# A linear-attention stage of a macaron block: the output projection one round later, statistics and inverse roots of two tiles at once, features behind the state reads

## The chip, the core and the metric

The kernel runs on one core of a Trainium2 chip. The engines of the core are named as the profile names them: PE (TensorE, matrix products; PEld is its loading of weights), DVE (VectorE), ACT (ScalarE), POOL (GpSimd) and SP (SyncE, here the engine that issues most transfers). They run side by side, each through its own list of instructions in order, and wait for one another by semaphores. The metric is the device time of one execution in microseconds (us); lower is better.

## What is computed

The input is 4096 rows (2 sequences of 2048) of 256 numbers in float32. Three blocks follow each other, each added to what it reads: half of a mixture-of-experts feed-forward, then linear attention with a second mixture of experts, then the same feed-forward again. The change lies in the attention alone:

```python
def phi(x):
    return jax.nn.elu(x) + 1.0
def attention(x, Wq, bq, Wk, bk, Wv, bv, Wg, bg, Wo, bo):
    q = phi(apply_rope(heads(x @ Wq + bq)))
    k = phi(apply_rope(heads(x @ Wk + bk)))
    v = heads(x @ Wv + bv)
    g = heads(jax.nn.sigmoid(x @ Wg + bg))
    ...
    def step(carry, inp):            # over chunks of 64 rows
        S, Z = carry
        qc, kc, vc, gc = inp
        S = S + jnp.einsum('bhtd,bhte->bhde', kc, vc)
        Z = Z + kc.sum(axis=2)
        num = jnp.einsum('bhtd,bhde->bhte', qc, S)
        den = jnp.einsum('bhtd,bhd->bht', qc, Z)[..., None] + 1e-06
        return ((S, Z), gc * (num / den))
    ...
    return out @ Wo + bo
```

There are 16 heads of 16 numbers. The rows are normalised (mean and variance of the row) before the attention, and the sum of input and attention is normalised again by its mean square for the router and the experts that follow.

## The kernel before, in words

**The stage.** `attention` works on tiles of 128 rows, 32 of them, taken alternately from the two sequences: tile r even is from the first, odd from the second. Every tile goes through some 25 steps. The order of each engine is written by hand: `rounds` takes a list of pairs (lag, step), and in round n an engine does, in the order of its list, every step for the tile n - lag. With 32 tiles and the largest lag 12 there are 44 rounds. The rounds with every step in them are 12 to 31. Below, "even" and "odd" rounds are meant by n.

**One tile's way.** DVE makes the statistics of the row (`stat`: bn_stats, then bn_aggr), POOL the inverse root and the shift from them (`root`: add epsilon, power -0.5, multiply), ACT normalises (`norm`), PE transposes (`turn_a`), ACT and DVE split the result in a rounded part and a rest (`split_at`, `split_low`), PE makes queries and keys (`project_qk`) and values and gates (`project_vg`), each as products of three passes. ACT copies queries and keys out (`copy_qk`), DVE and POOL rotate them (both steps are called `rotate`; POOL's is three tensor_tensor), ACT makes exponential and positive part (`exp_rot`), DVE the features (`feature`, writes ma_phi). PE adds the chunks to the state (`chunks`), DVE reads the state out (`state0`, `state1`), PE makes the numerators (`numerators`, writes ma_ps_num; it is transposed queries, `turn_q` and `copy_qt`, times state), DVE divides (`divide`: four instructions, the last writes ma_o). PE transposes that (`turn_o`), ACT and DVE split it (`copy_ot`, `split_o`), PE makes the output projection (`project_o`, six products into ma_ps_o), DVE adds it to the row (`add_out`), POOL adds the input to it (`residual`) and SP stores it. The second norm has `sum_squares` and `normalise_h` on ACT and `row_roots` on POOL, which already takes two tiles at once, then `turn_h`, `copy_ht`, `score` and `keep_score` for the router.

**Shared space.** Transposed output and output projection lie in the two halves of one accumulation bank, ma_ps_o. `turn_o` of tile r therefore waits for `add_out` of tile r-1, and `divide` of r for its own o.

**The names in the trace** leave out numbers: ma_x_all stands for x_all and x2_all, ma_v for v1, ma_root for root2. ma_w_lo is the rest part of the weights, which DVE makes once, in round 1 (`weights_low`, two instructions).

## Time and profile before

| | us |
|---|---|
| median of 3 runs | 2378.57 (2375.07 to 2379.89) |
| the profiled execution | 2372.61 |
| its span in the trace | 2370.8 |
| PE busy | 2214.9 (93%) |
| DVE busy | 1680.5 (71%) |
| ACT busy | 902.3 (38%) |
| POOL busy | 884.7 (37%) |

The attention stage reaches from 783 to 1037 us of the span, 254 us or 11% of it. What stands before and behind it is not touched. The busy shares of the table are of the whole span; within the stage they are quite different, and the views to read are those of the stage: busy time of each engine in stretches of 20 us, and the timelines of single engines, where the sign of a bound engine is that each instruction starts where the one before it ends.

### The profile page before, as it was taken

The numbers are of one execution on the slowest core, as the hardware profiler recorded it, in microseconds if no ns is written. First come the engines' busy times: TensorE is split into PE (matmuls) and PEld (weight loads), VectorE is DVE, ScalarE is ACT, GpSimd is POOL, SyncE is SP. The second block draws the span as 40 slices with busy tenths as digits, with TensorE's granted clock in tenths as the row PEclk, the third lists the DMA queues.
The fourth block names the chain that finished last, engine by engine and source line by source line (L and its number), as shares of the span: only waits on it lengthen the run. The fifth ranks groups of instructions, "written<-read, shape, count | busy, mean of one in ns | idle before, by whom it ended". The sixth has DMA issues, their size and how long they took to land. (4 is left out here: it accounts for less than half of the span.)

```text
span 2370.8 us, 38149 instructions
## 1 busy us (share of the span) xinstructions
PE 2214.9 (93%) x13596; PEld 1931.6 (81%) x13596; DVE 1680.5 (71%) x3681; ACT 902.3 (38%) x1673; POOL 884.7 (37%) x920
## 2 busy tenths in 40 slices
PE   6998999999999699947999999968998999999998
PEld 5887888888889477736889999967887888888887
DVE  5785777777777588865766666645776777777775
ACT  5221333333333477722333333335222333333332
POOL 4201233333322589813524444434201333232332
PEclk9998999999999799968999999989998999999999
DMA  5003455355443411113424444443013445444442
GB/s 181 28 28 115 117 126 135 110 141 127 118 134 79 124 59 41 39 51 83 87 51 85 84 86 86 66 106 103 32 36 119 134 111 145 126 119 129 127 134 45
DMA packets 154108, 228.05 MB, mean 96 GB/s; under 512 B 33344, under 2 KB 104512, under 8 KB 153920
## 3 DMA queue, kind: packets, MB, share of 16 engines
q1 hardware_dynamic: 103664, 158.42, 21.5%
q0 software_dynamic: 39936, 55.93, 13.6%
q10 hardware_dynamic: 10320, 11.27, 1.4%
q8 instruction: 109, 1.79, 0.3%
q14 instruction: 79, 0.65, 0.1%
HBM read 171.16 MB, written 54.39 MB: 95 GB/s over the span
## 5 line engine op out<-in xcount | busy, mean ns | idle before, releaser
L1184 ACT ACTIVATE me_act_f<-me_in,me_bias 128x512 f32<-128x512 f32 (+1 forms) x192 | 119.2, 621 | 298.0 <-PE me_in L142 295.5
L1184 ACT ACTIVATE f2e_silu<-f2e_in,f2e_bias 128x512 f32<-128x512 f32 (+1 forms) x136 | 90.3, 664 | 340.5 <-PE f2e_in L142 293.1
L1184 ACT ACTIVATE f1e_silu<-f1e_in,f1e_bias 128x512 f32<-128x512 f32 (+1 forms) x136 | 90.3, 664 | 339.9 <-PE f1e_in L142 291.7
L140 PE MATMUL f2e_in<-f2e_xt_hi,f2e_w_hi 128*128 128x512 f32 (+1 forms) x544 | 208.5, 383 | 4.0 <-DVE f2e_xt_lo L1252 2.3
L140 PE MATMUL f1e_in<-f1e_xt_hi,f1e_w_hi 128*128 128x512 f32 (+1 forms) x544 | 208.5, 383 | 3.9 <-DVE f1e_xt_lo L1252 2.3
L142 PE MATMUL f1e_in<-f1e_xt_hi,f1e_w_lo 128*128 128x512 f32 (+1 forms) x544 | 207.8, 382 | 0.0
L142 PE MATMUL f2e_in<-f2e_xt_hi,f2e_w_lo 128*128 128x512 f32 (+1 forms) x544 | 207.7, 382 | 0.0
L141 PE MATMUL f1e_in<-f1e_xt_lo,f1e_w_hi 128*128 128x512 f32 (+1 forms) x544 | 207.4, 381 | 0.0
L141 PE MATMUL f2e_in<-f2e_xt_lo,f2e_w_hi 128*128 128x512 f32 (+1 forms) x544 | 207.1, 381 | 0.0
L140 PE MATMUL me_down<-me_w_hi,me_act_hi 128*128 128x256 f32 x640 | 184.0, 288 | 0.0
L141 PE MATMUL me_down<-me_w_lo,me_act_hi 128*128 128x256 f32 x640 | 180.2, 282 | 0.0
L142 PE MATMUL me_down<-me_w_hi,me_act_lo 128*128 128x256 f32 x640 | 179.8, 281 | 0.0
L1290 DVE SCALAR_TENSOR_TENSOR f1e_act_f<-f1e_in,f1e_bias,f1e_silu 128x512 f32<-128x512 f32 (+1 forms) x136 | 97.7, 719 | 107.6 <-ACT f1e_silu L1184 81.8
L1290 DVE SCALAR_TENSOR_TENSOR f2e_act_f<-f2e_in,f2e_bias,f2e_silu 128x512 f32<-128x512 f32 (+1 forms) x136 | 97.7, 718 | 107.4 <-ACT f2e_silu L1184 82.5
L1293 DVE CAST me_act_hi<-me_act_f 128x512 fp32r<-128x512 f32 (+1 forms) x192 | 74.4, 388 | 128.7 <-ACT me_act_f L1184 122.5
L1039 POOL DMA_INDIRECT after_moe<-me_out,me_sid x78 | 128.5, 1647 | 84.4 <-DVE me_out L1306 62.9
L1039 POOL DMA_INDIRECT after_ffn<-f1e_out,f1e_sid x62 | 99.5, 1604 | 146.1 <-DVE f1e_out L1306 132.1
L1039 POOL DMA_INDIRECT out<-f2e_out,f2e_sid x62 | 99.4, 1604 | 146.2 <-DVE f2e_out L1306 132.2
L140 PE MATMUL me_in<-me_xt_hi,me_w_hi 128*128 128x512 f32 (+1 forms) x384 | 138.6, 361 | 10.2 <-DVE me_act_lo L1294 8.3
L140 PE MATMUL f2e_down<-f2e_w_hi,f2e_act_hi 128*128 128x256 f32 x512 | 147.3, 288 | 0.8 <-DVE f2e_act_lo L1294 0.5
L140 PE MATMUL f1e_down<-f1e_w_hi,f1e_act_hi 128*128 128x256 f32 x512 | 147.3, 288 | 0.8 <-DVE f1e_act_lo L1294 0.5
L142 PE MATMUL f1e_down<-f1e_w_hi,f1e_act_lo 128*128 128x256 f32 x512 | 144.2, 282 | 0.0
(459 smaller groups left out, 7001.0 us busy)
## 6 DMA issues: line engine op xcount, KB each, us to landing
f_raw<-in_ffn_w SPq DMA_DIRECT2D x256, 384.0 KB, 3.6
m_raw<-in_moe_w SPq DMA_DIRECT2D x64, 256.0 KB, 2.9
f1s_x_all<-in_x SPq DMA_DIRECT2D x8, 512.0 KB, 7.4
after_ffn<-f1s_out SPq DMA_DIRECT2D x8, 512.0 KB, 2.9
after_moe<-ma_x_all SPq DMA_DIRECT2D x32, 128.0 KB, 1.7
m_h<-ma_h SPq DMA_DIRECT2D x32, 128.0 KB, 1.7
f2s_x_all<-after_moe SPq DMA_DIRECT2D x8, 512.0 KB, 7.9
out<-f2s_out SPq DMA_DIRECT2D x8, 512.0 KB, 3.1
```

What stands on the lines that cost most here:

```text
L140: pe.matmul(out, lh, rh, start=first, stop=False, skip_group_check=True)
L141: pe.matmul(out, lh, rl, start=False, stop=False, skip_group_check=True)
L142: return pe.matmul(out, ll, rh, start=False, stop=last, skip_group_check=True)
L1039: pool.indirect_dma_start(out=acc, out_offset=bass.IndirectOffsetOnAxis(ap=sid[:, j:j + 1], axis=0), in_=out_tile(e, b, j), in_offset=None ...
L1184: act.activation(dst[:, st % 2, 0:n], ps_in[st % 2][0][:, 0:n], func, bias=bias[:, b, f:f + 1]).then_inc(silu_done, 1)
L1290: own.step(dve.scalar_tensor_tensor(act_n, ps_in[st % 2][1][:, 0:n], bias[:, b, F_T + f:F_T + f + 1], silu[:, st % 2, 0:n], ALU.add, ALU.m ...
L1293: own.step(dve.tensor_copy(hi_n, act_n))
```

## The change

Four things are done.

- `project_o` (PE) goes from lag 7 and the end of the list to lag 8 and the third place: behind `score` and `turn_q` and ahead of `numerators`. Its products for a tile therefore follow in the next round, with only `score` and `turn_q` between where they stood and where they stand.
- `stat` and `root` become `stats_of_pair` and `roots`. Both do tiles r and r+1 in even rounds and nothing in odd ones. DVE does two bn_stats and then two bn_aggr. POOL does four instructions for the two tiles (negated mean and epsilon of two numbers a row, power and product of four) instead of three for each. `roots` has lag 0 where `root` had lag 1, so both tiles are done a round before `norm` needs the first. The rings of the small tiles go from 2 to 4, and the ring checks look four tiles back.
- The pair of statistics stands first in DVE's list, ahead of `add_out`.
- `feature` (DVE) goes behind `state1` and `state0`, where it stood ahead of them.

PE across the border of two full rounds, before (ma_ps_vg are values and gates, ma_ps_o the output projection, the two rows on ma_ps_qs `score` and `turn_q`):

```order
L142 MATMUL ma_ps_vg<-ma_w_hi,ma_at_lo 128x512
L140 MATMUL ma_ps_o<-ma_wo_hi,ma_ot_hi 128x256
L141 MATMUL ma_ps_o<-ma_wo_lo,ma_ot_hi 128x256
L142 MATMUL ma_ps_o<-ma_wo_hi,ma_ot_lo 128x256
...
L1612 MATMUL ma_ps_qs<-ma_router,ma_ht 128x8 x2
L1657 MATMUL ma_ps_qs<-ma_ident,ma_phi 128x128 x2
L1692 MATMUL ma_ps_num<-ma_state,ma_qt 64x136 x4
L1647 MATMUL ma_state<-ma_v1,ma_phi 128x136 x4
```

and the same place now:

```order
L142 MATMUL ma_ps_vg<-ma_w_hi,ma_at_lo 128x512
L1616 MATMUL ma_ps_qs<-ma_router,ma_ht 128x8 x2
L1661 MATMUL ma_ps_qs<-ma_ident,ma_phi 128x128 x2
L140 MATMUL ma_ps_o<-ma_wo_hi,ma_ot_hi 128x256
L141 MATMUL ma_ps_o<-ma_wo_lo,ma_ot_hi 128x256
L142 MATMUL ma_ps_o<-ma_wo_hi,ma_ot_lo 128x256
...
L1696 MATMUL ma_ps_num<-ma_state,ma_qt 64x136 x4
L1651 MATMUL ma_state<-ma_v1,ma_phi 128x136 x4
```

The six products of the output projection are moved behind two short steps and stay ahead of the numerators.

POOL, an even round, before (L1582 and L1584 are `row_roots`, L1543 to L1547 `root`, L1575 `residual`, L1553 `add_bo`, L1565 and L1571 the rotation):

```order
L1582 TENSOR_SCALAR ma_root2<-ma_sums 128x2
L1584 TENSOR_TENSOR ma_root2<-ma_root2,ma_neg_half 128x2
L1543 TENSOR_SCALAR ma_mv<-ma_mv 128x1
L1545 TENSOR_TENSOR ma_rs<-ma_mv,ma_neg_half 128x2
L1547 TENSOR_SCALAR ma_shift<-ma_rs,ma_mv 128x2
L1575 TENSOR_TENSOR ma_x_all<-ma_x_all,ma_x2_all 128x256
L1553 TENSOR_TENSOR ma_x2_all<-ma_x2_all,ma_bo 128x256
L1565 TENSOR_TENSOR ma_rot_b<-ma_qk,ma_rope 128x32x8 x2
L1571 TENSOR_TENSOR ma_rot<-ma_rot_a,ma_rot_b 128x512
```

and now:

```order
L1586 TENSOR_SCALAR ma_root2<-ma_sums 128x2
L1588 TENSOR_TENSOR ma_root2<-ma_root2,ma_neg_half 128x2
L1545 TENSOR_SCALAR ma_neg_mean<-ma_mv 128x2
L1546 TENSOR_SCALAR ma_mv<-ma_mv 128x2
L1548 TENSOR_TENSOR ma_rs<-ma_mv,ma_neg_half 128x4
L1550 TENSOR_TENSOR ma_shift<-ma_rs,ma_neg_mean 128x4
L1579 TENSOR_TENSOR ma_x_all<-ma_x_all,ma_x2_all 128x256
L1557 TENSOR_TENSOR ma_x2_all<-ma_x2_all,ma_bo 128x256
L1569 TENSOR_TENSOR ma_rot_b<-ma_qk,ma_rope 128x32x8 x2
```

The odd round before has L1543 to L1547 as well and no L1582 and L1584; now it begins with `residual`. Two odd and even instances of three instructions have become one of four.

DVE at the start of the stage, before:

```order
L1826 CAST ma_pick<-ma_pick_f 128x128
L1833 BN_STATS ma_stats<-ma_x_all 128x6
L1837 BN_AGGR ma_mv<-ma_stats 128x2
L1939 SCALAR_TENSOR_TENSOR ma_w_lo<-ma_w_raw,ma_scale,ma_w_hi 128x1024 x2
L1833 BN_STATS ma_stats<-ma_x_all 128x6
L1837 BN_AGGR ma_mv<-ma_stats 128x2
```

and now:

```order
L1830 CAST ma_pick<-ma_pick_f 128x128
L1839 BN_STATS ma_stats<-ma_x_all 128x6 x2
L1844 BN_AGGR ma_mv<-ma_stats 128x2 x2
L1946 SCALAR_TENSOR_TENSOR ma_w_lo<-ma_w_raw,ma_scale,ma_w_hi 128x1024 x2
L1839 BN_STATS ma_stats<-ma_x_all 128x6 x2
```

The statistics of tile 1 stand ahead of the two weight instructions, where they stood behind them.

The diff:

```diff
--- before.py
+++ after.py
@@ -1433,9 +1433,9 @@
         sums, root2 = s.sb("sums", [P, T]), s.sb("root2", [P, T])
         h, ht = s.sb("h", [P, H_RING, D]), s.sb("ht", [P, 2, K, P])
         router_raw, router = s.sb("router_raw", [P, K, MOE_E]), s.sb("router", [P, K, MOE_E])
-        neg_half = s.sb("neg_half", [P, 2])
-        stats, mv = s.sb("stats", [P, 2, 6]), s.sb("mv", [P, 2, 4])
-        rs, shift = s.sb("rs", [P, 2, 2]), s.sb("shift", [P, 2, 2])
+        neg_half = s.sb("neg_half", [P, 2, 2])
+        stats, mv = s.sb("stats", [P, 4, 6]), s.sb("mv", [P, 4, 4])
+        rs, shift, neg_mean = s.sb("rs", [P, 4, 2]), s.sb("shift", [P, 4, 2]), s.sb("neg_mean", [P, 4])
         a = s.sb("a", [P, 2, D])
         at_hi, at_lo = s.sb("at_hi", [P, 2, K * P], F32R), s.sb("at_lo", [P, 2, K * P], F32R)
         qk, rot_a, rot_b, rot, er, pos_part = (
@@ -1535,16 +1535,20 @@
             pool.memset(neg_half[:], -0.5).then_inc(own_pow, 1)
             pool.wait_ge(own_pow, 1)
 
-            def root(r):
-                u = r % 2
-                pool.wait_ge(stat_done, r + 1)
-                if r >= 2:
-                    pool.wait_ge(a_done, r - 1)
-                pool.tensor_scalar(mv[:, u, 2:3], mv[:, u, 1:2], EPS, None, ALU.add).then_inc(own_var, 1)
-                pool.wait_ge(own_var, r + 1)
-                pool.tensor_tensor(rs[:, u], mv[:, u, 1:3], neg_half[:], ALU.pow).then_inc(own_pow, 1)
-                pool.wait_ge(own_pow, r + 2)
-                pool.tensor_scalar(shift[:, u], rs[:, u], mv[:, u, 0:1], -1.0, ALU.mult, ALU.mult).then_inc(rs_done, 1)
+            def roots(r):
+
+                if r % 2 == 0:
+                    pair = slice(r % 4, r % 4 + 2)
+                    pool.wait_ge(stat_done, r + 2)
+                    if r >= 4:
+                        pool.wait_ge(a_done, r - 2)
+                    pool.tensor_scalar(neg_mean[:, pair], mv[:, pair, 0], -1.0, None, ALU.mult)
+                    pool.tensor_scalar(mv[:, pair, 2], mv[:, pair, 1], EPS, None, ALU.add).then_inc(own_var, 1)
+                    pool.wait_ge(own_var, r // 2 + 1)
+                    pool.tensor_tensor(rs[:, pair], mv[:, pair, 1:3], neg_half[:], ALU.pow).then_inc(own_pow, 1)
+                    pool.wait_ge(own_pow, r // 2 + 2)
+                    pool.tensor_tensor(shift[:, pair], rs[:, pair], neg_mean[:, pair].unsqueeze(2).to_broadcast([P, 2, 2]),
+                                       ALU.mult).then_inc(rs_done, 1)
 
             def add_bo(r):
                 if r == 0:
@@ -1581,9 +1585,9 @@
                     pool.wait_ge(sum_done, r + 2)
                     pool.tensor_scalar(root2[:, pair], sums[:, pair], 1.0 / D, None, ALU.mult).then_inc(own_mean, 1)
                     pool.wait_ge(own_mean, r // 2 + 1)
-                    pool.tensor_tensor(root2[:, pair], root2[:, pair], neg_half[:], ALU.pow).then_inc(root2_done, 1)
-
-            rounds([(10, row_roots), (1, root), (8, residual), (2, add_bo), (3, rotate)])
+                    pool.tensor_tensor(root2[:, pair], root2[:, pair], neg_half[:, 0], ALU.pow).then_inc(root2_done, 1)
+
+            rounds([(10, row_roots), (0, roots), (8, residual), (2, add_bo), (3, rotate)])
 
         @block.tensor
         def _(pe):
@@ -1710,8 +1714,8 @@
                                   [x[:, k, :] for x in (wo_hi, wo_lo)], k == 0, k == K - 1)
                 ins.then_inc(wo_done, 1)
 
-            rounds([(12, score), (6, turn_q), (7, numerators), (5, chunks), (6, last_chunk), (3, project_qk), (7, turn_o),
-                    (11, turn_h), (2, turn_a), (3, project_vg), (7, project_o)])
+            rounds([(12, score), (6, turn_q), (8, project_o), (7, numerators), (5, chunks), (6, last_chunk), (3, project_qk),
+                    (7, turn_o), (11, turn_h), (2, turn_a), (3, project_vg)])
 
         @block.scalar
         def _(act):
@@ -1729,12 +1733,12 @@
                 act.copy(bias_rows[:], bias[:, QK]).then_inc(rows_rounded, 1)
 
             def norm(r):
-                u = r % 2
-                act.wait_ge(rs_done, r + 1)
+                u, q = r % 2, r % 4
+                act.wait_ge(rs_done, r // 2 + 1)
                 if r >= 2:
                     act.wait_ge(a_turned, r - 1)
-                act.activation(x2_all[:, tile(r)], x_all[:, tile(r)], ACT.Identity, bias=shift[:, u, 1:2], scale=rs[:, u, 1:2])
-                act.activation(a[:, u], x_all[:, tile(r)], ACT.Identity, bias=shift[:, u, 0:1], scale=rs[:, u, 0:1]
+                act.activation(x2_all[:, tile(r)], x_all[:, tile(r)], ACT.Identity, bias=shift[:, q, 1:2], scale=rs[:, q, 1:2])
+                act.activation(a[:, u], x_all[:, tile(r)], ACT.Identity, bias=shift[:, q, 0:1], scale=rs[:, q, 0:1]
                                ).then_inc(a_done, 1)
 
             def split_at(r):
@@ -1825,16 +1829,19 @@
             dve.wait_ge(own_ones, 2)
             dve.tensor_copy(pick[:], pick_f[:]).then_inc(pick_done, 1)
 
-            def stat(r):
-                u = r % 2
-                dve.wait_ge(loaded(r), 16)
-                if r >= 2:
-                    dve.wait_ge(stat_done, r - 1)
-                dve.bn_stats(stats[:, u], x_all[:, tile(r)]).then_inc(stats_done, 1)
-                wait_apart(dve, stats_done, r + 1)
-                if r >= 2:
-                    wait_apart(dve, a_done, r - 1)
-                dve.bn_aggr(mv[:, u, 0:2], stats[:, u]).then_inc(stat_done, 1)
+            def stats_of_pair(r):
+
+                if r % 2 == 0:
+                    if r >= 4:
+                        dve.wait_ge(stat_done, r - 2)
+                    for i in (r, r + 1):
+                        dve.wait_ge(loaded(i), 16)
+                        dve.bn_stats(stats[:, i % 4], x_all[:, tile(i)]).then_inc(stats_done, 1)
+                    wait_apart(dve, stats_done, r + 2)
+                    if r >= 4:
+                        wait_apart(dve, a_done, r - 2)
+                    for i in (r, r + 1):
+                        dve.bn_aggr(mv[:, i % 4, 0:2], stats[:, i % 4]).then_inc(stat_done, 1)
 
             def split_low(r):
                 dve.wait_ge(at_hi_done, r + 1)
@@ -1939,8 +1946,8 @@
                     dve.scalar_tensor_tensor(w_lo[:, k], w_raw[:, k], scale[:, k:k + 1], as_f32(w_hi[:, k]), ALU.mult,
                                              ALU.subtract).then_inc(w_lo_done, 1)
 
-            rounds([(8, add_out), (0, stat), (7, divide), (4, feature), (6, state1), (5, state0), (3, rotate), (7, split_o),
-                    (2, split_low), (3, add_vg_bias)], after=(1, weights_low))
+            rounds([(0, stats_of_pair), (8, add_out), (7, divide), (6, state1), (5, state0), (4, feature), (3, rotate),
+                    (7, split_o), (2, split_low), (3, add_vg_bias)], after=(1, weights_low))
 
 
 def attention_and_moe(nc, tag, x_in, acc, w, consts, last):
```

## Rows read from the trace of the kernel before

**Rows 1.** Stretch of the stage: us, busy (x count) per engine, PE clock, DMA share, GB/s
```profile
940.00:960.00 20.00, 19.59 (x139) 15.51 (x139) 17.30 (x46) 15.33 (x44) 18.87 (x28) 1.00 0.14 46
```

**Rows 2.** Timeline of POOL over two rounds: start us, us, engine, line, operation, [idle before]
```profile
881.24 0.24 POOL L1582 TENSOR_SCALAR ma_root<-ma_sums 128x2 f32<-128x2 f32 x1
...
882.53 0.74 POOL L1543 TENSOR_SCALAR ma_mv<-ma_mv 128x1 f32<-128x1 f32 x1
...
884.41 0.74 POOL L1575 TENSOR_TENSOR ma_x_all<-ma_x_all 128x256 f32<-128x256 f32 x1
...
888.64 0.28 POOL L1543 TENSOR_SCALAR ma_mv<-ma_mv 128x1 f32<-128x1 f32 x1
...
890.57 0.74 POOL L1575 TENSOR_TENSOR ma_x_all<-ma_x_all 128x256 f32<-128x256 f32 x1
...
894.69 0.24 POOL L1582 TENSOR_SCALAR ma_root<-ma_sums 128x2 f32<-128x2 f32 x1
```

**Rows 3.** Timeline of PE, one round and the two ends of the steady stretch
```profile
854.63 0.50 PE L1637 MATMUL ma_ps_qk<-ma_bias_rows,ma_pick 128*128 128x512 f32 x1
...
892.15 0.39 PE L140 MATMUL ma_ps_o<-ma_wo_hi,ma_ot_hi 128*128 128x256 f32 x1 [0.17 <-DVE ma_ot_lo L1918]
...
892.97 0.51 PE L1612 MATMUL ma_ps_qs<-ma_router,ma_ht 128*128 128x8 f32 x4
...
896.70 0.38 PE L1701 MATMUL ma_ps_o<-ma_ident,ma_o 128*128 128x128 f32 x2
...
899.47 0.51 PE L1612 MATMUL ma_ps_qs<-ma_router,ma_ht 128*128 128x8 f32 x4
...
1002.89 0.50 PE L1637 MATMUL ma_ps_qk<-ma_bias_rows,ma_pick 128*128 128x512 f32 x1
```

**Rows 4.** Timeline of POOL in the first front: the four-element form of the same statistics
```profile
10.20 0.24 POOL L308 TENSOR_SCALAR f1s_neg_mean<-f1s_mv 128x4 f32<-128x4 f32 x1
...
10.82 1.04 POOL L310 TENSOR_TENSOR f1s_rstd<-f1s_var_eps,f1s_neg_half 128x4 f32<-128x4 f32 x1
...
11.94 0.20 POOL L311 TENSOR_TENSOR f1s_shift<-f1s_neg_mean,f1s_rstd 128x4 f32<-128x4 f32 x1
```

**Rows 5.** Start of the stage: issues, DVE, POOL, PE; the last is from the DMA view
```profile
784.04 0.80 SPq L1506 DMA_DIRECT2D ma_x_all<-after_ffn  x2
...
789.85 2.45 DVE L1939 SCALAR_TENSOR_TENSOR ma_w_lo<-ma_w_raw,ma_scale,ma_w_hi 128x1024 fp32r<-128x1024 f32 x2
...
791.29 1.61 POOL L1545 TENSOR_TENSOR ma_rs<-ma_mv,ma_neg_half 128x2 f32<-128x2 f32 x1
...
796.93 0.77 PE L1637 MATMUL ma_ps_qk<-ma_bias_rows,ma_pick 128*128 128x512 f32 x1 [1.73 <-DVE ma_bias_rows L1933]
...
ma_x_all<-after_ffn SPq DMA_DIRECT2D x1, 128.0 KB, 6.9
```

**Rows 6.** Timeline of PE at the first output projection
```profile
821.75 0.44 PE L1701 MATMUL ma_ps_o<-ma_ident,ma_o 128*128 128x128 f32 x2 [0.59 <-DVE ma_o L1910]
...
825.95 0.39 PE L140 MATMUL ma_ps_o<-ma_wo_hi,ma_ot_hi 128*128 128x256 f32 x1 [2.14 <-DVE ma_ot_lo L1918]
```

**Rows 7.** Last rounds of the stage: timeline of ACT and PE
```profile
1016.31 0.38 ACT L1803 COPY ma_ht<-ma_ps_ah 128x256 f32<-128x256 f32 x1
...
1017.74 0.51 PE L1612 MATMUL ma_ps_qs<-ma_router,ma_ht 128*128 128x8 f32 x4
...
1018.45 0.69 PE L1692 MATMUL ma_ps_num<-ma_state,ma_qt 128*64 128x136 f32 x8
```

**Rows 8.** Timeline of DVE in the middle of the stage
```profile
882.50 0.69 DVE L1877 SCALAR_TENSOR_TENSOR ma_phi<-ma_er,ma_pos_part 128x512 f32<-128x512 f32 x1
...
887.98 0.87 DVE L1905 SCALAR_TENSOR_TENSOR ma_div<-ma_tanh,ma_den 128x256 f32<-128x256 f32 x1
...
894.43 0.17 DVE L1900 TENSOR_SCALAR ma_den<-ma_ps_num 128x16 f32<-128x16 f32 x1
...
895.39 0.42 DVE L1910 TENSOR_TENSOR ma_o<-ma_ps_num,ma_div 128x256 f32<-128x256 f32 x1
```

## Prediction

> **What bounds the kernel now.** Only the attention stage is touched, so I read the busy time in stretches of 20 us first. In the middle of the stage [rows 1] PE is busy 19.59 of 20 us, POOL 18.87, DVE 17.30, ACT 15.33, at the full PE clock. Two engines are nearly full, and a busy share cannot say which sets the pace. So I read the timelines of single engines over two rounds (an even and an odd one, since `row_roots` runs in even rounds only). On POOL every instruction starts within 0.1 us of the end of the one before, and the pattern repeats after 894.69 - 881.24 = 13.45 us [rows 2]. On PE the round that starts with the scores at 892.97 has no wait and takes 899.47 - 892.97 = 6.50 us, while the round before it waits for the rest part of the output's transpose [rows 3]. Two rounds of PE without waits are 13.0 us. From the first to the last row on ma_bias_rows [rows 3] 22 rounds pass in 1002.89 - 854.63 = 148.26 us, 6.74 each, or 13.48 a pair: POOL's figure. So POOL sets the pace, and PE is 0.45 us a pair behind it. That 0.45 is nearly all that a faster POOL can bring in the middle of the stage.
>
> **POOL, per pair of rounds.** Removed: two `root` of three instructions, 884.41 - 882.53 = 1.88 and 890.57 - 888.64 = 1.93 us, together 3.81 [rows 2]. Added: one group of four instructions. Its power and product of four numbers a row and two smaller ones are in the trace already, in the first front: from 10.20 to 11.94 + 0.20, which is 1.94 us [rows 4]. POOL's pair becomes 13.45 - 3.81 + 1.94 = 11.6 us. Part of the removed time was not work. The addition of epsilon took 0.74 us where DVE was writing the features beside it (882.50 to 883.19) and 0.28 where it was not [rows 2, 8], so some 0.46 a time is blocking, which will now fall on other POOL instructions. There are two features and two quotients a pair; with 0.46 for two or three of them POOL comes to 12.5 to 13.0. I take 12.6, below PE's 13.0. The Trainium skill, "SBUF — State Buffer", section "SBUF: two separate sides", says that GpSimd and a VectorE instruction with two SBUF inputs hold a shared port pair exclusively, and the later one waits for the whole instruction of the other; by that rule the pair could lose more than I take, and this rival is priced below from rows.
>
> **PE, the middle of the stage.** The move of `project_o` keeps PE's work. What was late before, the rest part of ma_ps_o [rows 3], is then needed 0.7 us later, since `score` and `turn_q` come first. What is late next is the quotient: `turn_o` stands 896.70 - 892.97 = 3.73 us into a round before and some 0.7 us (six products) later now, at 4.4. I lay out an even round with PE never waiting. DVE ends its last round 0.9 us into PE's, makes the statistics (two bn_stats and two bn_aggr; estimate 1.3 us, from some 0.4 for each instruction of 256 numbers a row, as in [rows 8], and 0.2 for each small one), adds the output (0.4, less the overlap) and starts the quotient at 2.6. From ma_den to the end of ma_o are 895.39 + 0.42 - 894.43 = 1.38 us [rows 8], so o is there at 4.0, 0.4 before it is wanted. In an odd round there are no statistics, DVE waits for the numerators (2.1) and is done at 3.5, 0.9 ahead. The features come 1 us or more after POOL's rotation is ready, and PE wants them a round later; state reads ahead of them cost nothing. The idle DVE time (2.7 of 20 us, rows 1) covers the rest. So PE goes to 6.50 where nothing slips. The transposes now stand on both sides of the six products, which the trace does not show: bound 0 to 0.1 us a round. I take 6.55 instead of 6.74: 22 x 0.19 = **-4.2 us**, with ends 22 x 0.24 = -5.3 and 0.
>
> **The start of the stage.** Here the change adds a wait. The first two tiles of the input are issued from 784.04 on, two transfers in 0.80 us, and the second needs 6.9 us to land [rows 5], so it is there at about 791.35. Before, DVE began the weights' rest part at 789.85, right behind the statistics of tile 0 (2.45 us, two instructions) [rows 5]. Now DVE stands at the statistics of tile 1 until 791.35, ends them at 792.3 (one long and two small ones behind the landing) and makes the weights from 792.3 to 794.7. Queued behind that wait on DVE are the weights' rest part and everything after; waiting for it are POOL's roots of tile 0, then ACT's `norm`, PE's first transpose and, 4.0 us behind POOL's power (791.29 + 1.61 = 792.90), the first queries and keys at 796.93 [rows 5]. The power of tile 0 took 1.61 us beside the weights instead of 0.7, so it was blocked to their end. Now POOL's first two small ones and the power are beside the weights in the same way: power free at 794.7 or, if epsilon is blocked too, 795.0, and done 1.04 later [rows 4], at 795.8 to 796.0 instead of 792.90. That is **+2.9 us**, range +1.5 (if POOL gets between the two weight instructions) to +3.3. PE has nothing else to do meanwhile, so it all counts.
>
> **First output projection.** PE waits 0.59 us for the first o and 2.14 for its rest part [rows 6]. Round 7 is odd, so the statistics (by the same estimate 0.6 us) no longer stand ahead of the first quotient, and the state reads go ahead of features that wait for ACT anyway. Both waits become shorter, by 0.6 and some 0.5, and `turn_q` fills 0.3 of what is left: **-1.1 us**, -0.5 to -1.6. The four rounds before every step runs have PE waits of 0.1 to 0.2 for the same rest part: **-0.3**.
>
> **Last rounds.** From round 36 on PE waits for the split of o, makes the projection, then `score`, `turn_q` and the numerators: 1018.45 - 1017.74 = 0.71 us lie between projection and numerators [rows 7]. Now they lie ahead of the projection. But the score needs ACT's copy of the transposed h, which starts at 1016.31 and takes 0.38 [rows 7], so the projection starts up to 0.5 us later than at present. 0.2 to 0.3 are left, four times, and a little at round 35: **-1.2 us**, -0.3 to -1.8.
>
> **Sum.** -4.2 + 2.9 - 1.1 - 0.3 - 1.2 = -3.9 us. Against the profiled execution (2372.61, of which 2370.8 are the span) that is 2368.7. The runs have a median of 2378.57, 6 us above the profiled one; from that median I get **2374.7 us**, 0.16% less.
>
> **Rivals.**
> *A shorter start and a full pace.* POOL's first instructions get between the two weight instructions (+1.5) and PE reaches 6.50 (-5.3): -5.3 + 1.5 - 1.1 - 0.3 - 1.2 = -6.4, so 2372.2. For it speaks that the epsilon of tile 0 did get through beside the weights; against it that the power did not.
> *POOL stays the bound.* If features and quotients block it at each of the four meetings by the 0.46 to 0.6 seen, the pair is 11.6 + 1.8 = 13.4 and the middle brings nothing: +2.9 - 1.1 - 0.3 - 1.2 = +0.3 or, with 0.1 a pair, -0.8: 2377.8. For it speaks that a quotient and a POOL instruction did lengthen each other (0.87 instead of 0.42 [rows 8]); against it that this happened three times a pair at most while POOL had no gap at all.
> *The quotient comes late behind the paired statistics; this one ends slower.* In even rounds the quotient has a margin of 0.4 us. POOL's power of four (1.04 us [rows 4]) now runs at about 3.3 into the round, the quotient at 3.1. If the power and the `residual` behind it (0.74 [rows 2]) hold the quotient, o is 1.0 to 1.8 late and PE waits x = 0.6 to 1.4 a pair. The middle is then 11 x (x - 0.48), and with the rest (+0.3) the kernel is slower than before from x = 0.45 on, and by over 0.2% from x = 0.9. At x = 1.0: 11 x 0.52 + 0.3 = +6.0, 2384.6. The rule of the skill named above would allow it, if POOL's instructions win each time. Against it: in the trace the quotient is lengthened by 0.45 at most, every second round.
> *The moves are not what they seem.* The order is written by hand and the listing shows each move where the diff has it, so I give this nothing.
>
> **Chances.** A measurement of this kernel tells about 0.2% (4.8 us) from no change. The forecast gets 0.50, and its own range, -6 to -2, lies a third beyond -4.8: 0.18 faster, 0.32 same. The shorter start gets 0.22, faster. POOL as the bound gets 0.18, same. The late quotient gets 0.10, slower. Together faster 0.40, same 0.50, slower 0.10. The range goes from the lower ends together (-5.3 + 1.5 - 1.6 - 0.5 - 1.8 = -7.7, 2370.9) to the case of POOL as the bound with a start of +3.3 and a small gain at the end (+1.9, 2380.5).
>
> **What would show it.** In the trace of after, the first row on ma_bias_rows should stand 2.9 us later than at present, the 22 rounds between the same two tiles should take 144 us and not 148, POOL should have gaps before its rotation (waiting for ACT's copy of queries and keys), and PE should have no wait at the output projection in full rounds. If PE waits for ma_o in even rounds, the third rival is at work; if POOL has still no gap, the second. The forecast is wrong as a whole if the PE round itself grows, by the products standing between two transposes, by more than 0.1 us.

## Result and the profile after

| | before | after |
|---|---|---|
| median, us | 2376.21 (2368.62 to 2379.95, 20 runs) | 2369.36 (2364.68 to 2377.27, 20 runs) |
| ratio of the means, 95% interval | | 0.9974 (0.9965 to 0.9983) |
| profiled execution, us | 2372.61 | 2364.68 |
| its span | 2370.8 | 2362.5 |

The change makes the kernel 0.26% faster by this comparison. Both kernels were run again later, side by side: medians of 2374.70 and 2371.66, ratio 0.9989 (0.9978 to 0.9999), 0.11% faster. In us the two comparisons are -6.2 (-8.3 to -4.0) and -2.6 (-5.2 to -0.2). The forecast said -3.9 and 2374.7. The median of 2369.36 lies 1.5 us under the lower end of the range, 2370.9. The forecast started from 2378.57 for the kernel before, the median of its first three runs; with twenty runs it has 2376.21.

The spans of the two profiles differ by 8.3 us, and that is more than the change does in its stage. I cut each trace at landmarks of the stage: its first instruction on DVE, the first row on ma_bias_rows, the same row of tiles 5, 9 and 31, the last `turn_o`, and the first DVE instruction of the experts behind the stage. "2nd" is another execution of the same kernel, the runs c2 and c1 below.

| us | before | before, 2nd | after | after, 2nd | forecast of the difference |
|---|---|---|---|---|---|
| start of the stage to tile 0 | 13.94 | 14.63 | 16.67 | 16.38 | +2.9 |
| tile 0 to 5 | 32.95 | 32.35 | 31.98 | 31.35 | -1.1 |
| tile 5 to 9 | 24.75 | 24.77 | 24.81 | 25.22 | -0.3 |
| tile 9 to 31 (22 rounds) | 148.26 | 148.27 | 141.98 | 141.97 | -4.2 |
| tile 31 to the last `turn_o` | 22.53 | 25.90 | 22.92 | 23.70 | -1.2, with the next row |
| from there to the experts | 13.21 | 14.31 | 14.68 | 14.69 | |
| the stage | 255.64 | 260.23 | 253.04 | 253.31 | -3.9 |
| unchanged code behind it | 1332.17 | 1330.13 | 1327.14 | 1330.35 | 0 |

The middle repeats to 0.01 us; the last rounds differ by 4.5 us between two executions of the kernel before. The unchanged code behind the stage differs by up to 7.6 us over the fifteen profiles of this study (1327.1 to 1334.7, with no order by kernel). Of the 8.3 us between the first two spans only 255.64 - 253.04 = 2.6 lie in the stage; 5.0 lie behind it and 0.7 ahead of it, in code that was not changed. By the means of two profiles each the stage gave 257.9 - 253.2 = 4.8 us.

**The middle.** Of the stretch that answers [rows 1] the page of after says:

```profile
940.00:960.00 20.00, 20.00 (x145) 16.77 (x144) 17.85 (x50) 15.74 (x44) 17.18 (x26) 1.00 0.12 41
```

PE is busy all the time (20.00 of 20 us, 19.59 before), and POOL has gone from 18.87 to 17.18. The timeline of PE over a round, against [rows 3]:

```profile
898.27 0.51 PE L1616 MATMUL ma_ps_qs<-ma_router,ma_ht 128*128 128x8 f32 x4
...
898.80 0.37 PE L140 MATMUL ma_ps_o<-ma_wo_hi,ma_ot_hi 128*128 128x256 f32 x1
...
902.68 0.38 PE L1705 MATMUL ma_ps_o<-ma_ident,ma_o 128*128 128x128 f32 x2
...
904.72 0.51 PE L1616 MATMUL ma_ps_qs<-ma_router,ma_ht 128*128 128x8 f32 x4
```

A round takes 904.72 - 898.27 = 6.45 us, even and odd alike, and no row of PE in the 22 rounds shows idle time. The projection stands right behind `turn_q` and waits for nothing. The timeline of POOL, against [rows 2]:

```profile
893.51 0.23 POOL L1586 TENSOR_SCALAR ma_root<-ma_sums 128x2 f32<-128x2 f32 x1
893.82 0.71 POOL L1588 TENSOR_TENSOR ma_root<-ma_root,ma_neg_half 128x2 f32<-128x2 f32 x1
894.51 0.22 POOL L1545 TENSOR_SCALAR ma_neg_mean<-ma_mv 128x2 f32<-128x2 f32 x1
894.79 0.27 POOL L1546 TENSOR_SCALAR ma_mv<-ma_mv 128x2 f32<-128x2 f32 x1
895.14 1.02 POOL L1548 TENSOR_TENSOR ma_rs<-ma_mv,ma_neg_half 128x4 f32<-128x4 f32 x1
896.25 0.55 POOL L1550 TENSOR_TENSOR ma_shift<-ma_rs,ma_neg_mean 128x4 f32<-128x4 f32 x1
...
901.58 0.92 POOL L1557 TENSOR_TENSOR ma_x_all<-ma_x_all,ma_bo 128x256 f32<-128x256 f32 x1
903.54 1.42 POOL L1569 TENSOR_TENSOR ma_rot_b<-ma_qk,ma_rope 128x256 f32<-128x256 f32 x2 [1.04 <-ACT ma_qk L1754]
...
906.40 0.22 POOL L1586 TENSOR_SCALAR ma_root<-ma_sums 128x2 f32<-128x2 f32 x1
```

The four paired instructions take 896.75 - 894.51 = 2.24 us where two `root` took 3.81. In front of its rotation POOL now waits 1.04 us for ACT's copy of queries and keys, once a pair, in the odd round; that is the sign named in the prediction. The pair lasts 906.40 - 893.51 = 12.89 us, PE's two rounds, so without this wait POOL would need 11.85 and not the 12.6 of the prediction. The second quotient of the pair still meets a POOL instruction (0.97 instead of 0.43 us, answering [rows 8]), without harm:

```profile
900.92 0.97 DVE L1912 SCALAR_TENSOR_TENSOR ma_div<-ma_tanh,ma_den 128x256 f32<-128x256 f32 x1
...
907.47 0.43 DVE L1912 SCALAR_TENSOR_TENSOR ma_div<-ma_tanh,ma_den 128x256 f32<-128x256 f32 x1
```

**The start**, against [rows 5], in the timelines of DVE, POOL, ACT and PE:

```profile
790.70 0.43 DVE L1839 BATCH_NORM_STATS2 ma_stats<-ma_x_all 128x6 f32<-128x256 f32 x1 [1.80 <-DMA ma_x_all<-after_ffn]
...
791.40 2.45 DVE L1946 SCALAR_TENSOR_TENSOR ma_w_lo<-ma_w_raw,ma_scale,ma_w_hi 128x1024 fp32r<-128x1024 f32 x2
```

```profile
792.80 1.13 POOL L1546 TENSOR_SCALAR ma_mv<-ma_mv 128x2 f32<-128x2 f32 x1
794.02 1.06 POOL L1548 TENSOR_TENSOR ma_rs<-ma_mv,ma_neg_half 128x4 f32<-128x4 f32 x1
```

```profile
795.40 0.60 ACT L1740 ACTIVATE ma_x_all<-ma_x_all,ma_shift,ma_rs 128x256 f32<-128x256 f32 x1 [6.21 <-POOL ma_shift L1550]
```

```profile
798.99 0.77 PE L1641 MATMUL ma_ps_qk<-ma_bias_rows,ma_pick 128*128 128x512 f32 x1 [1.69 <-DVE ma_bias_rows L1940]
```

DVE waits 1.80 us for the landing of tile 1, with tile 0 long there; the weights' rest part, and POOL's epsilon beside it (1.13 instead of 0.27 us), start that much later, and everything to the first queries follows.

### The profile page after: what moved, and what is told of

It is laid out like the page before. It is cut to its first block and busy times, and to the rows that moved or that the text cites. A ratio compares the mean times of both kernels' runs of the same rounds, so it can differ in the third digit from the quotient of the medians.

```text
span 2362.5 us, 38053 instructions
## 1 busy us (share of the span) xinstructions
PE 2207.7 (93%) x13596; PEld 1932.6 (82%) x13596; DVE 1676.7 (71%) x3681; ACT 896.5 (38%) x1673; POOL 865.6 (37%) x888
## 3 DMA queue, kind: packets, MB, share of 16 engines
q0 software_dynamic: 39936, 55.93, 13.7%
## 5 line engine op out<-in xcount | busy, mean ns | idle before, releaser
L140 PE MATMUL f2e_down<-f2e_w_hi,f2e_act_hi 128*128 128x256 f32 x512 | 147.5, 288 | 0.8 <-DVE f2e_act_lo L1294 0.5
L140 PE MATMUL f1e_down<-f1e_w_hi,f1e_act_hi 128*128 128x256 f32 x512 | 147.5, 288 | 0.8 <-DVE f1e_act_lo L1294 0.5
```

The source lines that it names most:

```text
L140: pe.matmul(out, lh, rh, start=first, stop=False, skip_group_check=True)
```

## Experiments

All are compared with the kernel before, run on the same chip in the same session; the sessions were on different chips (e1 to e4 on one, c1 and e6 to e8 on a second, e5 and e9 on a third, c2 to c4 on a fourth). Timed results are given as the median in us and as the ratio to the kernel before. "Pairs" stands for `stats_of_pair` and `roots`. "Start", "middle" and "last part" are the first row, the fourth row and the sum of the fifth and sixth rows of the table above.

**e1, the pairs alone.** The orders of before, with the paired steps in place of the single ones:

```diff
-            rounds([(8, add_out), (0, stat), (7, divide), (4, feature), (6, state1), (5, state0), (3, rotate), (7, split_o),
+            rounds([(8, add_out), (0, stats_of_pair), (7, divide), (4, feature), (6, state1), (5, state0), (3, rotate), (7, split_o),
```

> The kernel before with one part of the change: statistics and roots of two tiles at once (POOL's four instructions a pair instead of six, rings of 4). Output projection, features and the place of the statistics behind add_out stand as before. Theory (POOL set the pace): the 22 rounds between the ma_bias_rows products of tiles 9 and 31, 148.3 us before and 142.0 after the change, come to 143 to 146 here, POOL shows gaps before its rotation, the first queries and keys come 2.7 us later than before from the start of the stage, and the time is 0 to 3 us below before. Rival (the place of the projection gave the gain, since PE waited for ma_ot_lo): the 22 rounds stay at 147 or more, and with the later start the kernel is 1.5 to 3 us slower than before.

Measured: start 16.57, middle 142.09, from tile 31 to the experts 41.6 us; timed 2376.11 against 2374.35, ratio 1.0007 (0.9996 to 1.0017). The pairs alone bring the whole gain of the middle, 6.2 us, which is more than was expected (143 to 146), and alone cost the start. The timed result is no gain at all, where 0 to 3 us had been expected. In the profiled execution the start takes 2.6 us of the gain and the last part 5.8, both against the first profile of before, whose last part is the shortest of the eleven without idle products (below). Most of this last part fell at half the granted clock, as the stretches show (columns as in [rows 1]); whether that is so in the other eleven executions of e1 no profile shows, so the missing gain is explained for one execution alone:

```profile
1010.00:1016.00 6.00, 5.22 (x32) 3.81 (x31) 2.82 (x8) 1.97 (x7) 1.00 (x2) 0.54 0.13 45
1016.00:1022.00 6.00, 5.57 (x27) 4.16 (x26) 2.18 (x7) 0.97 (x5) 0.72 (x1) 0.50 0.13 44
```

0.50 is 1.2 GHz, 1.00 is 2.4.

**e2, the projection's place alone** (PE's list of after, the rest of before):

```diff
-            rounds([(12, score), (6, turn_q), (7, numerators), ...
-                    (11, turn_h), (2, turn_a), (3, project_vg), (7, project_o)])
+            rounds([(12, score), (6, turn_q), (8, project_o), (7, numerators), ...
+                    (7, turn_o), (11, turn_h), (2, turn_a), (3, project_vg)])
```

> The kernel before with the output projection one round later, nothing else changed. Theory (POOL set the pace): the 22 rounds stay at 147.5 to 148.5 us, PE's wait goes from the projection to some other place, the time is 0 to 1.5 us below before. Rival (the projection's place gives the gain): 22 rounds in 142 to 144 us, time 4 to 6 us below before.

Measured: 2368.96, ratio 0.9976 (0.9967 to 0.9986); start 14.10, middle 145.04. The theory's 147.5 to 148.5 failed, and the rival's 142 to 144 was not reached either.

**e3, the features' place alone** (DVE's list with `feature` behind `state0`):

```diff
-            ... (7, divide), (4, feature), (6, state1), (5, state0), (3, rotate), ...
+            ... (7, divide), (6, state1), (5, state0), (4, feature), (3, rotate), ...
```

> The kernel before with the features behind the two state reads, nothing else changed. Theory: nothing in the middle of the stage, since POOL is full (22 rounds 147.5 to 148.5 us); the first quotient's transpose rest comes some 0.3 us earlier; time within 1 us of before. Rival (PE waited for ma_ot_lo because DVE stood waiting for the exponential ahead of the state reads): 22 rounds 145 to 147 us, 1.5 to 3 us faster.

Measured: 2372.35, ratio 0.9993 (0.9984 to 1.0001); start 14.64, middle 145.33. The theory failed here too; both numbers fit the rival, so its cause has to be told from POOL's by the timelines. In both e2 and e3 POOL has the instructions of before and no gap, and still its pair is shorter. From e2's timeline of POOL:

```profile
894.20 0.24 POOL L1582 TENSOR_SCALAR ma_root<-ma_sums 128x2 f32<-128x2 f32 x1
...
895.38 0.23 POOL L1543 TENSOR_SCALAR ma_mv<-ma_mv 128x1 f32<-128x1 f32 x1
895.70 1.03 POOL L1545 TENSOR_TENSOR ma_rs<-ma_mv,ma_neg_half 128x2 f32<-128x2 f32 x1
...
907.36 0.23 POOL L1582 TENSOR_SCALAR ma_root<-ma_sums 128x2 f32<-128x2 f32 x1
```

The pair is 907.36 - 894.20 = 13.16 instead of 13.45. In the even round epsilon takes 0.23 where it took 0.74 [rows 2], and the power, now beside the features, 1.03 where it took 0.72. The Trainium skill, "SBUF — State Buffer", section "SBUF: two separate sides", calls the shared ports an exclusive lock for whole instructions; that fits, since the loss of an instruction is then the rest of the other one, and moves with the phase between the two lists. In four meetings of a POOL instruction with a feature that had started before it, the feature had 0.66, 0.45, 0.47 and 0.57 us left (before, e2, e9, c4) and the POOL instruction lasted 0.51, 0.31, 0.32 and 0.43 longer than alone: each time the rest less 0.15.

The same can be summed over a pair. For every instruction of POOL but the first two of the rotation, "extra" is what it lasts beyond its shortest form in these traces (0.23 for the mean of squares and for epsilon in even rounds, 0.28 for epsilon in odd ones, 0.71 and 0.72 for the powers, 0.27 for the shift, 0.74 and 0.73 for the two additions, 1.27 for the last step of the rotation); means over nine pairs of the middle, us:

| | pair | extra | pair without extra | lengthened most |
|---|---|---|---|---|
| before | 13.46 | 1.22 | 12.24 | epsilon, shift |
| e2 | 13.18 | 0.93 | 12.25 | power, shift |
| e3 | 13.22 | 0.98 | 12.24 | power, shift or `residual` |
| e7 (below) | 12.99 | 0.74 | 12.25 | `residual`, power of `row_roots` |
| e9, slow (below) | 13.32 | 1.06 | 12.26 | power, shift |
| c4 (e9 again) | 13.00 | 0.74 | 12.26 | `residual`, power of `row_roots` |

In all six POOL has no gap over these pairs, and what is left without the extra is the same to 0.02 us. So each move, worthless in the forecast, takes 3 us off the middle by itself, and what it takes off is POOL's blocked time. That answers e3's rival: PE's wait for ma_ot_lo is gone there, but POOL still has no gap, and its blocked time accounts for the whole difference.

**e7, both moves, single statistics** (the edits of e2 and e3 together).

> The kernel before with the output projection one round later and the features behind the state reads; statistics and roots one by one as before. Each of the two alone took 3 us from the middle (145.0 and 145.3 instead of 148.3) although POOL had the same instructions and no gap. Theory (what changed is only how much of POOL's time is blocked by DVE's features and quotients; POOL still sets the pace): the two don't add up, 143.5 to 145.5 us in the middle with POOL without gaps, no loss at the start (14 us to the first product on ma_bias_rows), time 4 to 6 us below before, as good as the whole change. Rival (PE was waiting on its own loop with DVE, and the two relieve it one after the other): middle at 142 to 142.5, POOL with gaps, 7 us or more below before.

Measured: 2368.17 against 2374.70, ratio 0.9964 (0.9951 to 0.9978); start 15.16, middle 142.91, the pair 13.00 = two rounds of PE at 6.50. Neither forecast holds: the middle is shorter than the theory's 143.5 to 145.5, and POOL has none of the rival's gaps. PE waits for nothing and POOL has no gap: without any pairing of the statistics both are full, and the middle is at PE's own pace.

**e5, POOL relieved alone.** Before, with the bias added on 8 of 256 columns; the output lacks the bias elsewhere:

```diff
-                pool.tensor_tensor(x2_all[:, tile(r)], x2_all[:, tile(r)], bo[:], ALU.add).then_inc(xtb_done, 1)
+                pool.tensor_tensor(x2_all[:, tile(r), 0:8], x2_all[:, tile(r), 0:8], bo[:, 0:8], ALU.add).then_inc(xtb_done, 1)
```

> The kernel before, with one thing taken from POOL: the addition of the output bias (add_bo) covers 8 of its 256 columns in every round, so the output lacks the bias elsewhere. The order of every engine, the single statistics and the features stay as before. The addition takes 0.74 us of a round before, so POOL loses some 1.3 us of its 13.45 a pair, about what the paired roots take from it. Theory (POOL's pace is all that held the middle): the 22 rounds take 141.9 to 142.5 us, POOL gets gaps in front of its rotation, and PE waits for nothing but, briefly, the rest part of the output's transpose. Rival (only the paired statistics on DVE, or the moves, bring a full PE): the 22 rounds stay above 144.5. On the open point of PE's round (6.50 us without waits before, 6.45 after, from 512-column products that follow one another by 0.234 and 0.229 us): if PE runs them at the shorter pitch whenever it is the bound, the pitch is 0.229 here too; if it belongs to the paired roots themselves, it stays 0.234.

Measured: middle 143.16, 6.51 a round, 0.7 us over the end of what was expected and 5.1 less than before; one run, 2367.94. POOL has its gap, in every second round:

```profile
896.46 0.20 POOL L1553 TENSOR_TENSOR ma_x_all<-ma_x_all,ma_bo 128x8 f32<-128x8 f32 x1
...
903.25 1.44 POOL L1565 TENSOR_TENSOR ma_rot_b<-ma_qk,ma_rope 128x256 f32<-128x256 f32 x2 [0.76 <-ACT ma_qk L1750]
```

So the orders of before, on PE and DVE, allow PE its full pace; POOL's time was all that stood in the way, and PE shows no wait in the 22 rounds. The 512-column products follow one another by 0.234 us, as in before, and not by 0.229: the short pitch is not what PE does whenever it is the bound.

**e4, after with tiles 0 and 1 one by one**, all others in pairs (the semaphore counts shift by one with it):

```diff
+                if r < 2:
+                    dve.wait_ge(loaded(r), 16)
+                    dve.bn_stats(stats[:, r], x_all[:, tile(r)]).then_inc(stats_done, 1)
+                    wait_apart(dve, stats_done, r + 1)
+                    dve.bn_aggr(mv[:, r, 0:2], stats[:, r]).then_inc(stat_done, 1)
-                if r % 2 == 0:
+                elif r % 2 == 0:
```

> The changed kernel, but tiles 0 and 1 go one by one as before the change: statistics of tile 0, weights' rest part, statistics of tile 1, and POOL's roots of tile 0 alone first. Theory (the paired start costs 2.7 us and all of it counts): the first product on ma_bias_rows stands 13.9 us behind the first memset of the stage instead of 16.7, the 22 rounds stay at 142.0, and the kernel is 2 to 3 us faster than the changed one, 8 to 9 us below before. Rival (the later start is made up in the ramp, by clock or by waits that would come anyway): within 1 us of the changed kernel.

Measured: start 14.79 instead of 16.67, middle 141.97; timed 2370.82, ratio 0.9986 (0.9976 to 0.9995). DVE makes tile 0's statistics and goes on to the weights at once:

```profile
792.56 0.18 DVE L1845 BATCH_NORM_AGGREGATE ma_mv<-ma_stats 128x2 f32<-128x6 f32 x1
792.66 2.45 DVE L1958 SCALAR_TENSOR_TENSOR ma_w_lo<-ma_w_raw,ma_scale,ma_w_hi 128x1024 fp32r<-128x1024 f32 x2
```

Eleven profiles with single first statistics have starts of 13.7 to 15.2, mean 14.54; four with pairs 16.38 to 16.67, mean 16.51. The pair costs 2.0 us there. The timed gain of 2 to 3 us over the changed kernel is not shown: 0.9986 lies between the 0.9974 and the 0.9989 of the changed kernel, and the 8 to 9 us below before are 3.3.

**c1, after again.**

> The changed kernel once more, so that the three variants beside it are compared on the same chip. Expected from its first runs: 4 to 8 us below before; middle 22 rounds in 142.0 us; first product on ma_bias_rows 16.7 us behind the first memset. In its first trace PE's clock fell in rounds 36 and 38 of the last rounds and from the last transpose on; if that is chance, the length of the last part (from the last product on ma_bias_rows to the experts' first DVE instruction, 37.6 us there, 35.7 before the change) differs by 1 to 4 us here.

Measured: 2371.66 and the ratio 0.9989 given above, and the fourth column of the stage table. The start and the middle repeat to 0.3 and 0.01 us, the unchanged code behind the stage is 3.2 us longer. The expected 4 to 8 us below before are 2.6, and the last part is 0.8 us longer than in the first profile, not 1 to 4. Both intervals lie below 1, the second barely, so there is a gain, and the mean of the two comparisons puts it at 0.2%.

**e6, after with idle products in the last rounds.** Five products a round from round 36 on, into a bank that nothing reads any more:

```diff
+            def keep_busy(count):
+                def step(r):
+                    if r == T - 8:
+                        pe.wait_ge(v1_done, T)
+                    if r >= T - 8:
+                        for _ in range(count):
+                            pe.matmul(ps_vg[:], pick[:], bias_rows[:], start=True, stop=True, skip_group_check=True)
+                return step
-                    (7, turn_o), (11, turn_h), (2, turn_a), (3, project_vg)])
+                    (12, keep_busy(3)), (7, turn_o), (11, turn_h), (12, keep_busy(2)), (2, turn_a), (3, project_vg)])
```

> The changed kernel with extra products in the last eight rounds, where PE waits for the others: three of 512 columns before each output transpose and two behind each transpose of h, into a bank that nobody reads any more. Theory (the last rounds lose because PE's clock falls to half while it waits): granted clock 1.00 to the end of the stage, the last part 31 to 34 us instead of 37.6, and the kernel 3 to 6 us faster than the changed one. Rival (the last rounds are set by ACT and DVE and the clock hardly counts there): last part 36 us or more, time within 1.5 us of the changed kernel.

Measured: 2366.91, ratio 0.9962 (0.9949 to 0.9976), but in the profile 37.8 us from tile 31 to the experts, no less than after's 37.6. The timed gain over c1 (4.7 us by the medians) is not found in this profile's stage, so what it is due to is not shown by it. The clock tells why the stage gained nothing. It was 0.81 and 0.76 in the stretches 1004 to 1008 and 1008 to 1012 and 1.00 from 1012 to 1036, and the first idle product runs at 1010.56: the dip came before. The changed kernel has the same dip (0.82 and 0.76) and falls again only from 1020 on (0.52), when its last `turn_o` starts (1020.68). From there to the experts the clock does not matter: 14.66 us in e6 at 1.00, 14.68 in after at 0.50. The dip itself is in both.

**e8, e4 with the idle products.**

> The changed kernel with the first two tiles one by one and with the extra products of the last eight rounds. Theory (start and last rounds are independent losses): middle 142.0, start 14.0 to 14.8, last part 31 to 34; 10 to 13 us below before, and 5 to 8 us below the changed kernel. Rival (one of the two is made up elsewhere): not better than the better one of the two alone.

Measured: 2366.99, ratio 0.9961 (0.9948 to 0.9974); start 14.87, middle 141.97, last part 36.3, a stage of 249.28. Against e4 (37.8 for the last part) the idle products bring 1.5 us here, all of it ahead of the last `turn_o` (21.60 against 23.09). The last part is longer than the expected 31 to 34, and the ratio makes 9.3 us below before, where 10 to 13 had been expected.

The same two stretches of the last rounds, of after and then of e8:

```profile
1016.00:1022.00 6.00, 3.79 (x26) 2.77 (x26) 2.59 (x8) 2.05 (x8) 1.66 (x3) 0.85 0.20 67
1022.00:1028.00 6.00, 4.82 (x20) 4.02 (x20) 0.66 (x2) 3.29 (x12) 1.66 (x3) 0.50 0.20 66
```

```profile
1016.00:1022.00 6.00, 5.35 (x35) 3.64 (x31) 2.43 (x7) 2.02 (x8) 1.47 (x2) 1.00 0.21 68
1022.00:1028.00 6.00, 6.00 (x33) 4.37 (x33) 0.00 (x0) 2.96 (x11) 0.93 (x2) 1.00 0.26 89
```

In e8, and in c4 below, PE stays at 2.4 GHz up to the last `turn_o`; without idle products it is at 1.2 from some point on that differs between executions. In e6 and e9 the clock dipped once before or as they began.

**e9, e7 with the idle products.**

> The kernel before with the projection and the features moved, the statistics and roots of one tile at a time as before, and five idle products a round from round 36 on between the steps of PE, whose results nobody reads. Theory (the three terms are independent): a start of 14 to 15 us, a middle of 143 as in the kernel with both moves alone, last rounds at the full granted clock, so 21.6 to 21.9 from the last queries to the last turn_o, and a stage of about 250; timed, 0.35 to 0.5% less than before, as the other kernel without a start loss and with a busy PE. Rival (the granted clock of the last rounds is not what the idle products change, or it costs no time where ACT sets the pace): the last rounds at 22.9 or more and the time as in the kernel with both moves alone, 0.3 to 0.4% less.

Measured: 2366.92 against 2376.58, ratio 0.9959 (0.9945 to 0.9974). The profiled execution, though, was the kernel's second slowest (2373.06; the six are 2362.73 to 2373.61), with a middle of 146.52, last rounds of 22.98 to the last `turn_o` (21.64 in c4 below), a last part of 37.3 and a stage of 254.92. The middle has e7's instructions in e7's order, and its 22 rounds end before the first idle product. The theory named the three terms independent and fixed; the middle isn't. Nor was the clock of the last rounds full: it was 0.59 in the stretch 1012 to 1016, and the first idle product starts at 1014.25. Three second profiles followed.

> The kernel before, unchanged, profiled a second time. The kernel with both moves and single statistics took 142.91 us for its 22 middle rounds in one execution and, with idle products behind it that cannot reach back to these rounds, 146.52 in another, from the same instructions in the same order. So the pace under POOL may not be fixed by the order. Theory (POOL's blocked time depends on where in DVE's round its instructions fall, and that differs from execution to execution): the 22 rounds differ from 148.26 by over 0.5 us here, within 143.5 to 149. Rival (the pattern is fixed by the order): 148.1 to 148.4 again.

> The kernel with both moves and single statistics, unchanged, profiled a second time. Theory (two patterns of POOL's blocking): the 22 rounds lie anywhere from 142.9 to 146.6 us, and POOL's pair is 13.0 or 13.3 us by the instructions that are blocked. Rival (fixed by the order): 142.8 to 143.0 again.

> The kernel with both moves, single statistics and idle products in the last rounds, unchanged, profiled a second time. Theory (two patterns of POOL's blocking): the 22 rounds lie anywhere from 142.9 to 146.6 us. Rival (fixed by the whole program): 146.4 to 146.6 again.

Measured: the middle of before 148.27 (148.26), of e7 142.94 (142.91), of e9 142.91 (146.52). So before and e7 repeated in two profiles each, against the theory, and the program of e9 has shown two paces. Its two profiles come from different chips, so the runs do not tell whether the execution or the chip decides; e7, with the same middle, gave the fast pace on two chips. Timelines of POOL, in the slow execution of e9 and then in c4:

```profile
896.07 0.41 POOL L1582 TENSOR_SCALAR ma_root<-ma_sums 128x2 f32<-128x2 f32 x1
...
897.67 1.04 POOL L1545 TENSOR_TENSOR ma_rs<-ma_mv,ma_neg_half 128x2 f32<-128x2 f32 x1
...
904.48 0.81 POOL L1547 TENSOR_SCALAR ma_shift<-ma_rs,ma_mv 128x2 f32<-128x2 f32 x1
...
909.39 0.41 POOL L1582 TENSOR_SCALAR ma_root<-ma_sums 128x2 f32<-128x2 f32 x1
```

```profile
918.19 0.24 POOL L1582 TENSOR_SCALAR ma_root<-ma_sums 128x2 f32<-128x2 f32 x1
...
919.88 0.72 POOL L1545 TENSOR_TENSOR ma_rs<-ma_mv,ma_neg_half 128x2 f32<-128x2 f32 x1
...
926.40 0.27 POOL L1547 TENSOR_SCALAR ma_shift<-ma_rs,ma_mv 128x2 f32<-128x2 f32 x1
926.63 1.17 POOL L1575 TENSOR_TENSOR ma_x_all<-ma_x_all 128x256 f32<-128x256 f32 x1
```

The slow pattern has 13.32 us a pair and blocks three short instructions; the fast one has 13.00 and blocks the `residual` (1.17 instead of 0.74) and the power of `row_roots` (0.97 instead of 0.71). With two `root` a pair POOL's own time is close to PE's 13.0, and in each of these profiles one pattern holds through all 22 rounds. In all six profiles of kernels with pairs a pair of rounds takes 12.9 us (12.90 to 12.96).

## Why the prediction was right and wrong

The mechanism held and the time did not: the term of the middle was too small by 2.1 us, the base was 2.4 us too high, and the gains of the two moves on POOL had been put at nothing.

**POOL as the bound: right.** e5 shows it with nothing else touched, e1 with the real edit.

**The middle: right mechanism, sized at -4.2 where -6.3 was measured, 1 us beyond its outer end.** Two steps failed, each by 0.05 us a round, 22 times 0.05 = 1.1 us. One is the allowance for transposes on both sides of the projection: nothing of it is seen. The other is the 6.50 taken as PE's floor. It is 6.45 in e1, e4, e6, e8 and both profiles of after, and 6.50 in e5, e7, c3 and c4. It goes with the pairs, not with the moves and not with PE being the bound. The 512-column products start about 0.229 us apart instead of 0.234, and there are 13 in a round: 0.06. Why, the runs do not tell; PE's instructions are the same in before and e1. One rival was not tested: the larger small tiles of the pairs are allocated ahead of at_hi, at_lo and all tiles behind them, so every kernel with pairs also has these operands of PE at other addresses. No run has the one without the other, and the cause stays open.

POOL's own time was mis-sized as well, the other way: 12.6 a pair was taken and it needs 11.85, since less was blocked than the 0.9 allowed. That cost nothing, because PE is the bound at either.

**State reads ahead of features "cost nothing", and the projection's move only shifts PE's waits: true, but their gain was missed.** Each takes about 3 us from the middle alone, and both together 5.3, as much as relieving POOL does. I had treated POOL's blocked time as a quantity that falls on some instruction or other; it was 1.22 us a pair in before and 0.74 in e7, by where in DVE's list POOL's instructions land. Beside the pairs the moves bring nothing more to the middle: 142.09 without them, 141.98 with them.

**The start: right.** +2.9 was forecast, +2.7 found between the profiles, +2.0 between the means of many, by the chain that the text laid out; e4 takes it back. The three instructions beside or behind the weights took 1.08, 1.13 and 1.06 us.

**First projection: -1.0 against -1.1, by luck.** The stretch from tile 0 to 5 took 30.16 us in e7 and 32.37 in c3, the same kernel, so a difference of 1 us is not shown to be the change's, and the reasons do not hold. The wait for the first o has gone, but that for its rest part is 2.45 us, longer than the 2.14 of [rows 6]:

```profile
823.25 0.38 PE L1705 MATMUL ma_ps_o<-ma_ident,ma_o 128*128 128x128 f32 x2
...
827.91 0.39 PE L140 MATMUL ma_ps_o<-ma_wo_hi,ma_ot_hi 128*128 128x256 f32 x1 [2.45 <-DVE ma_ot_lo L1925]
```

The four rounds behind it took 0.3 us more by the means of two profiles, not 0.3 less.

**Last rounds: -1.2 was forecast, none is seen.** I costed them in durations at the full clock, and at that clock the gain is there: from tile 31 to the last `turn_o` before, e3 and e5, with the projection in its old place, take 22.50 to 22.53 us at 1.00 (but for the last 0.9 us at most), and e8 and c4, with it moved, 21.60 and 21.64 at 1.00, 0.9 less. But the granted clock falls to 0.50 during these rounds, and how long before the last `turn_o` it falls decides more: 22.53 and 25.90 us in two executions of before, 22.92 and 23.70 in after, 26.94 in e1. The whole last part has a mean of 38.1 in the eleven profiles without idle products and 36.9 in the four with them. The step that failed is the assumption that the profiled clock of before would stand. Behind the last `turn_o` that profile was a rare one too: 13.21 us to the experts, against 14.3 to 14.4 in all eight others with single statistics and 14.6 to 14.7 in the six with pairs, at 0.50 as at 1.00. Why, no run shows.

**The rivals.** *Shorter start and full pace*: half right, the pace and not the start. *POOL stays the bound*: false here, but it is what the first profile of e9 shows. *The late quotient*: false; it is lengthened by 0.54 us once a pair, and PE waits for no o.

**The sum.** With the sizes of the table (means of two profiles), +2.2 - 1.0 + 0.3 - 6.3 and 0.0 for the end give -4.8 for the stage, between the two timed comparisons. That the -3.9 came within 1 us is luck: the middle gave 2.1 more than its term and the start cost 0.7 less, but the end gave 1.2 less and the rounds behind the first projection 0.6 less. The range, -7.7 to +1.9 as a difference, holds both comparisons (-6.2 and -2.6). It missed as a time because its base of three runs lay 2.4 us above the median of 20: from 2376.21 its lower end would have been 2368.5. The middle closed at PE's 6.50 narrowed it by another 1.1.

**Which part is worth keeping.** Against before the ratios say: pairs alone +0.07%, projection -0.24, features -0.07, both moves -0.36, all -0.26 and -0.11, all with single first statistics -0.14, all with idle products -0.38, with both of these -0.39, both moves with idle products -0.41. In the one session that has both, the moves alone (0.9951 to 0.9978) and the whole change (0.9978 to 0.9999) just touch, in favour of the moves. So the pairs are not shown to add anything to the moves, though alone they bring the full middle. Between e6, e7, e8 and e9 the intervals overlap. How much of e6's gain over c1 is the clock of the last rounds stays open, since its stage is only 0.5 us shorter in the profile.

## To carry to other kernels

When an engine has no gap and a neighbour lengthens its instructions (here POOL and DVE), its period is not the sum of what its instructions take alone. An order change on the neighbour can then be worth as much as removing work, and two profiles of one program can differ. Merging the work of two tiles saves instructions in the steady rounds but makes the first one wait for the second tile's data; doing the first pair singly took 1.5 to 1.9 us out of the start in the traces, though no timed gain of it is shown. Judge a gain of a few us by stages and by several profiles, since single spans here moved by more in code that was not touched.

## What the runs showed of the hardware

- One program had a pair of rounds of 13.32 us in one profile and of 13.00 in another (e9, c4), each kept for 22 rounds; POOL had no gap in either, PE no wait in the second. A quotient of 0.42 us took 1.03 to 1.06 once a pair in the slow one, and POOL's power 1.04 instead of 0.72.
- A POOL instruction that meets a running feature of DVE lasts longer by what the feature has left less 0.15 us (0.51, 0.31, 0.32 and 0.43 longer at 0.66, 0.45, 0.47 and 0.57 left).
- POOL's power costs 0.72 us for two numbers a row and 1.02 to 1.06 for four, so pairing saves 0.4 us of it per pair. The rest of the 3.81 - 2.24 = 1.57 saved is from the small instructions, their starts and 0.7 less of blocked time (0.51 and 0.50 on epsilon and shift before, 0.34 on the shift after).
- Products of 128x512 with identical PE instructions start 0.233 to 0.234 us apart in the kernels without pairs and 0.229 to 0.231 in those with them, at a granted clock of 1.00 in both; their operands' addresses differ too.
- The granted clock in the last rounds fell from 1.00 to 0.50 at a different round in each execution of one kernel. Ahead of the last `turn_o` that goes with up to 3.4 us (22.53 and 25.90 in before); behind it the time was the same at either (14.66 and 14.68 in e6 and after). In e8 and c4, with idle products, the clock stayed at 1.00 up to the last `turn_o`.
